# Last layer of a graph network: per-head maxima by fused sum-and-maximum on VectorE, and three maxima with PSUM operands

## What was changed

The mask product on TensorE is dropped. ScalarE makes the mask once per pair instead (in place of a bf16 copy of the turned one-hot), and VectorE takes, for each head, the sum of logits and mask and its maximum in one operation. The new maximum is formed three times: into `mn`, into PSUM (`kept`, the operand of `drop`), and into the stored maxima, where it was copied before. TensorE's gather also waits for the third.

```diff
-                    def masked(half, u):
-                        nc.tensor.matmul(p_m[:, :, :], apart[:, :], free(hot_tb[u][:, :], [0, 2], [1, PAIR * P]), start=True, stop=False, skip_group_check=True)
+                    def spread_logits(half):
                         for j in range(2):
-                            ins = nc.tensor.matmul(p_m[:, j, :], sel[:, 2 * half + j, :], a3_t[:, :], start=False, stop=True, skip_group_check=True)
+                            ins = nc.tensor.matmul(p_m[:, j, :], sel[:, 2 * half + j, :], a3_t[:, :], start=True, stop=True, skip_group_check=True)
                         ins.then_inc(m["masked"], 1)
...
+                            wait("top_kept")
                             wait("max_made")
                             wait("uv_made")
...
-                    def front_halves(u):
-                        nc.scalar.copy(hot_tb[u][:, :], hot_t[u][:, :])
+                    def front_apart(u):
+                        nc.scalar.activation(apart[u][:, :], hot_t[u][:, :], ACT.Copy, bias=-NEVER, scale=NEVER)
...
+                    def take_max(h, off):
+                        dve.sem_inc(m["dve_seen"], 1)
+                        for j in range(2):
+                            ins = nc.vector.tensor_tensor_reduce(masked[:, j, :], p_m[:, j, :], off[:, :], 1.0, -NEVER, ALU.add, ALU.max, qm[:, h + j:h + j + 1])
+                        ins.then_inc(m["max_taken"], 1)
...
-                            nc.vector.tensor_reduce(qm[:, 0:2], p_m[:, :, :], AX.X, ALU.max).then_inc(m["max_taken"], 1)
+                            take_max(0, apart[(u - 2) % 4])
...
-                            nc.vector.tensor_reduce(qm[:, 2:4], p_m[:, :, :], AX.X, ALU.max).then_inc(m["max_taken"], 1)
+                            take_max(2, apart[(u - 2) % 4])
...
                             TT(mn[:, :], top_b, qm, ALU.max).then_inc(m["max_made"], 1)
+                            TT(kept, top_b, qm, ALU.max).then_inc(m["max_kept"], 1)
                             wait("a_dots_made")
                             TT(f[:, :, AT_D:MS], dots[:, :, 0, :], dots[:, :, 1, :], ALU.add).then_inc(m["a_done"], 1)
+                            wait("max_kept")
+                            TT(drop[:, :], top_b, kept, ALU.subtract).then_inc(m["drop_made"], 1)
                             wait("max_made")
-                            TT(drop[:, :], top_b, mn[:, :], ALU.subtract).then_inc(m["drop_made"], 1)
+                            dve.sem_inc(m["dve_seen"], 1)
+                            wait("drop_made")
+                            TT(top_b, top_b, qm, ALU.max).then_inc(m["top_kept"], 1)
                             wait("logits_done")
...
-                            wait("drop_made")
-                            dve.sem_inc(m["dve_seen"], 1)
-                            nc.vector.tensor_copy(top_b, mn[:, :])
                             wait("leaky_made")
```

More of the change, by code:

```diff
@@ L2210, in stage_layer3 @@
         bins = sb("pair_bins", [1, LEAD + BIN_PAIRS], I32)
-        sel, apart = sb("sel", [P, HEADS, P], BF16), sb("apart", [P, P], BF16)
+        sel = sb("sel", [P, HEADS, P], BF16)
         wp1, wp2 = sb("wp1", [P, D]), sb("wp2", [CV, D])
@@ L2312, in _ @@
                     v.done(nc.vector.tensor_copy(ident_b[:, :], K["ident"][:, :]))
-                    v.done(nc.vector.tensor_scalar(apart[:, :], K["ident"][:, :], 1.0, NEVER, ALU.subtract, ALU.mult))
                     dve.wait_ge(w_in, 16 * (LOADS - 11))
@@ L2357, in stage_layer3 @@
             hot = four("node_onehot", [P, PAIR, P])
-            hot_t, hot_tb = four("onehot_turned", [P, PAIR * P]), four("onehot_turned_b", [P, PAIR * P], BF16)
-            pay_t = sbi("edge_rows_turned", [P, P])
+            hot_t, apart = four("onehot_turned", [P, PAIR * P]), four("apart", [P, PAIR * P])
+            pay_t, masked = sbi("edge_rows_turned", [P, P]), sbi("masked_logits", [P, 2, PAIR * P])
             msg = sbi("message", [P, PAIR, D])
@@ L2382, in stage_layer3 @@
             uv = p_r[:, :, AT_UV:AT_UV + 3 * CV].rearrange("p s (i c) -> p s i c", i=3)
-            qm = p_r[:, 0, 512 - HEADS:512]
+            qm, kept = p_r[:, 0, 512 - HEADS:512], p_r[:, 0, 512 - 2 * HEADS:512 - HEADS]
             p_t = ps("p_turn_heads_v", [P, PAIR, 512])
@@ L2399, in stage_layer3 @@
                     "logits_done", "alphas_made", "tanh_done", "gate_made", "lsum_made", "a3_made", "a3_turned", "a3_copied", "heads_done",
-                    "max_made", "drop_made", "max_gathered", "shrink_done", "ea_made", "ex_done", "sg_made", "val_made", "b_done", "z_made", "summed", "acc_done")
+                    "max_made", "max_kept", "top_kept", "drop_made", "max_gathered", "shrink_done", "ea_made", "ex_done", "sg_made", "val_made", "b_done", "z_made", "summed", "acc_done")
             twice = ("f_turned", "f_copied", "g_turned", "g_copied", "masked", "max_taken")
@@ L2540, in _ @@
                             wait("max_taken", 0, 1)
-                            masked(1, prev2)
+                            spread_logits(1)
                             wait("acc_done")
@@ L2590, in _ @@
                             wait("max_taken")
-                            masked(0, prev)
+                            spread_logits(0)
                 @block.scalar
@@ L2612, in _ @@
                     act.wait_ge(m["front_copied"], 1)
-                    front_halves(0)
+                    front_apart(0)
                     with act.Fori(0, TURNS // TURN) as it:
@@ L2650, in _ @@
                             wait("front_copied")
-                            front_halves((u + 1) % 4)
+                            front_apart((u + 1) % 4)
                             wait("sg_made")
@@ L2666, in _ @@
                     v = Steps(dve, m["steps"])
-                    for group in (pay, xg, hot, hot_t, hot_tb, F, G_, logit, axis_kept, (a3, Z, acc, shrink, mn, ea, drop)):
+                    for group in (pay, xg, hot, hot_t, apart, F, G_, logit, axis_kept, (a3, Z, acc, shrink, mn, ea, drop)):
                         for tile in group:
```

## What the kernel has to compute

```python
a = (m1_s @ W_alpha).reshape(e, H, AS_)          # H = 4 heads
a = jnp.where(a > 0, a, 0.2 * a)
a = jnp.sum(a * alpha_dot, axis=-1, keepdims=True)
amax = jax.ops.segment_max(a, dst, num_segments=n)
ex = jnp.exp(a - amax[dst])
den = jax.ops.segment_sum(ex, dst, num_segments=n)
alpha = ex / (den[dst] + 1e-16)
...
agg = jax.ops.segment_sum(alpha * h, dst, num_segments=n)
```

## Where the time went without the edit

| what | value |
|---|---|
| median of 3 runs | 10742.49 us (10736.98 to 10742.88) |
| profiled execution | 10728.52 us, span 10726.6 us |
| stretch 9000 to 9400 us: PE / DVE / ACT / POOL busy | 373.43 / 359.98 / 270.93 / 301.27 us, granted clock 1.00 |
| VectorE's wait before L2709 for TensorE's sums | 99.8 us in 324 waits |
| VectorE's wait before L2703, nothing shown | 110.6 us in 108 waits |
| TensorE's wait before L2571 for `leaky` | 65.2 us in 212 waits |
| VectorE, one-hot of 256 elements (L2686) | 414 ns |

### Profiler output for the unedited kernel

One profiled execution on the slowest core, in us unless ns is written; L12 is line 12 of the kernel. 1 busy time (PEld: TensorE's weight loads), 2 busy tenths in 40 slices (PEclk: granted clock), 3 DMA queues, 4 the chain that ended last, 5 costly groups with the idle time before them and its releaser, 6 DMA issues. The chain is left out here.

```text
span 10726.6 us, 243067 instructions
## 1 busy us (share of the span) xinstructions
PE 7974.5 (74%) x60118; PEld 5768.0 (54%) x60119; DVE 7615.8 (71%) x26426; ACT 4623.4 (43%) x15787; POOL 7136.0 (67%) x12018
## 2 busy tenths in 40 slices
PE   3322232259999688885777686899999999999997
PEld 1000000047777466654444443777777777777776
DVE  6333333368887777746555487899999999899997
ACT  0000000036666455532222100666666666666665
POOL 1777777777776677725777300777777777777775
PEclk9555556579999899978999897999999999999998
DMA  5111111023333333313333394111111111111111
GB/s 154 29 29 26 28 29 29 21 50 77 77 77 66 81 82 82 82 40 86 91 91 91 81 199 89 22 22 22 22 22 22 22 22 22 22 22 22 22 22 22
DMA packets 828472, 567.97 MB, mean 53 GB/s; under 512 B 588110, under 2 KB 763941, under 8 KB 825674
## 3 DMA queue, kind: packets, MB, share of 16 engines
q0 software_dynamic: 218720, 330.70, 12.5%
q1 hardware_dynamic: 596842, 196.50, 10.3%
q10 hardware_dynamic: 12480, 35.51, 0.9%
HBM read 482.70 MB, written 79.57 MB: 52 GB/s over the span
## 5 line engine op out<-in xcount | busy, mean ns | idle before, releaser
L2444 POOL DMA_INDIRECT l_source_rows<-node_table,l_edge_rows x866 | 853.9, 986 | 953.0 <-DMA l_edge_rows<-rows_by_dst 691.5
L585 PE MATMUL rank<-onehots,upper_h 128*128 128x427 f16 x812 | 374.4, 461 | 1375.9 <-DVE pos L536 1369.6
L535 DVE CUSTOM_DVE_ANT_0 junk<-rank,onehots 128x401 f16<-128x401 f32 x812 | 458.5, 565 | 1165.1 <-POOLq L609 1165.0
L1710 POOL DMA_INDIRECT l2s_node_rows<-node_table,l2s_edge_rows x864 | 858.0, 993 | 500.0 <-issue 262.6
L1327 POOL DMA_INDIRECT l1s_tile_rows<-node_table,l1s_tile_rows x864 | 861.1, 997 | 356.3 <-issue 252.0
L585 PEld LDWEIGHTS rank<-onehots,upper_h 128*128 128x128 f16 x812 | 81.6, 100 | 1864.4 <-DVE pos L536 1863.4
L605 POOL DMA_INDIRECT rows_by_src<-row_s,pos_i x812 | 782.1, 963 | 436.1 <-issue 432.2
L908 POOL DMA_INDIRECT l_source_rows<-node_table,l_edge_rows x880 | 882.0, 1002 | 279.3 <-issue 208.1
L605 POOL DMA_INDIRECT rows_by_dst<-row_d,pos_i x812 | 784.2, 966 | 267.5 <-issue 267.5
L1723 ACT ACTIVATE l2s_rows_by_edge<-l2s_node_rows,l2s_edge_rows 128x160 f32<-128x160 f32 x864 | 299.2, 417 | 854.6 <-DMA l2s_node_rows<-node_table,l2s_edge_rows 849.0
L976 PE MATMUL l_p_sum<-l_messages,l_node_onehot 128*128 128x384 f32 x1728 | 610.0, 496 | 8.0 <-ACT l_messages L930 3.7
(11 more groups left out here) (580 smaller groups left out, 27117.7 us busy)
## 6 DMA issues: line engine op xcount, KB each, us to landing
l_xv_by<-h_turned_l SPq DMA_DIRECT2D x120, 320.0 KB
l_source_rows<-node_table,l_edge_rows POOLq DMA_INDIRECT x1746
l_xs_by<-h_turned_l SPq DMA_DIRECT2D x40, 640.0 KB
rows_by_src<-pad_rows_s ACTq DMA_DIRECT2D x16, 1053.0 KB
l1s_tile_rows<-rows_by_src SPq DMA_DIRECT2D x216, 78.0 KB
l2s_edge_rows<-rows_by_src SPq DMA_DIRECT2D x216, 78.0 KB
l_edge_rows<-rows_by_dst SPq DMA_DIRECT2D x220, 72.0 KB, 2.1
l_edge_rows<-rows_by_dst SPq DMA_DIRECT2D x433, 36.0 KB
```

The source lines that it names most:

```text
L535: nc.vector.tensor_tensor_reduce(junk[:, t % SETS, RS], rank[:, 1, t % STREAMS, RS], hots[:, t, RS], 1.0, 0.0, ALU.mult, ALU.add, pos[:, k ...
L585: nc.tensor.matmul(to, K["upper_h"][:, way, :], hots[:, (t - STREAMS) % TPC, :], start=False, stop=False, skip_group_check=True)
L1710: pool.indirect_dma_start(xg[k][:, s, :], None, table, bass.IndirectOffsetOnAxis(ap=pay[k][:, s, S_DST:S_DST + 1].bitcast(U32), axis=0)).t ...
L2444: pool.indirect_dma_start(xg[u][:, s, :], None, K["table0"], bass.IndirectOffsetOnAxis(ap=pay[u][:, s, D_SRC:D_SRC + 1].bitcast(U32), axis ...
```

## Forecast, written ahead of the run

The last layer was taken as bound by VectorE and TensorE handing work to each other without slack; 324 turns growing 0.08 us and 108 growing 0.30 us gave 26 + 32 = 58 us, to 10800 us, range 10700 to 10890.

## On the chip

New time over old: 1.0115, so slower.

The changed kernel took 10864.31 us (median of 6 runs, 10850.79 to 10876.66) against 10739.74 us before in the same comparison: a ratio of 1.0115, with a 95% interval of 1.0102 to 1.0128, that is 124.6 us more. 10800 us had been forecast. The profiled execution took 10851.35 us, its span 10849.5 us.

The account below looks back on a forecast made before the run.

Parts of the forecast that it names:

- four fused operations instead of two reductions: VectorE, last layer: four fused operations take 1.36 us against two reductions costing about 0.60 us each, 0.15 us more.
- the stretch from `leaky` through TensorE to the first reduction: Last layer, 324 turns where VectorE waits for TensorE's sums: one dropped mask product on the path saves 0.22 us a turn.
- From the reduction to the next `leaky`: VectorE's queue in the last layer: this part of a turn grows by about 0.30 us.
- the extra maximum, `drop` and the third maximum: VectorE: extra maximum costs 0.13 us; `drop` and third maximum together cost 0.32 us where `drop` cost 0.30.
- At the loop's return: Last layer, 108 turns: each grows by 0.30 us, 32 us in all.
- The copy that went: VectorE, behind `leaky`: the 222 ns copy is credited nothing, since VectorE runs into TensorE's head products there anyway.
- The rival: VectorE's total work bounds, copy counts in full: -0.12 us a turn, 10690 us; faster by over 0.2% given 0.24.

## Review

### Why the prediction had the direction and not the size

The forecast was 58 us more: 0.08 us in each of the 324 turns inside a loop body and 0.30 us in each of the 108 at the loop's return. Measured were 124.6 us more, and by the traces 0.381 us in a turn inside a body (123 us) and -0.011 us in one at the return. The forecast's split was the reverse of what happened, so that its nearness to the measured time is partly luck.

**Main cause of the loss: four fused operations instead of two reductions.** With the plain reductions put back in the changed kernel (and the mask left out) the time fell from 10864.3 to 10750.7 us, by 113.6 of the 124.6 us. With the mask product gone and the fused operations in, but the maximum formed once as before the change, the kernel took 10819.5 us, 78 us more than before. The trace shows two costs. A pair of them holds VectorE 0.72 us against 0.60 for a reduction, and the operation behind each pair costs 0.04 us more: 0.32 us a turn, where the forecast had 0.15. The forecast had priced them at 0.34 us each from a fused operation of 401 elements in the first stage, whose accumulator read took 0.08 us, into SBUF; here the read takes 0.142 us, into PSUM. That the place it goes to makes the difference is likely and was not tested. And VectorE's wait for TensorE now sits in a semaphore instruction of its own in front of each pair: inside a body the first fused operation starts 0.466 us after the last logit product, a plain reduction 0.308 us. This 0.16 us had not been priced. No kernel takes the semaphore instruction out alone, so how the 113.6 us divide is read from the traces only.

**The step that failed: the stretch from `leaky` through TensorE to the first reduction, inside a body.** It was to shrink by 0.22 us and grew by 0.083 us. The mask product's removal did give its 0.22: of two kernels that differ in the mask products, both with three maxima and plain reductions, the one without has the reduction 0.215 us earlier. What the forecast had put at nothing ate it up: TensorE's gather waits for the third maximum ahead of its two other waits, which held the head products back by 0.15 us (0.145 us up to the reduction with the three maxima alone), and the first fused operation's later start behind its semaphore instruction cost another 0.16 us. The three sum to 0.09 us more, near the measured 0.083. The path itself was right here: each of the shifts on TensorE reached the reduction in full.

**Inside the rest of the turn two errors cancelled, which is luck.** From the reduction to the next `leaky` 0.30 us were forecast and 0.298 us measured inside a body. But the fused operations cost 0.32 us of it and not 0.15, and the extra maximum, `drop` and the third maximum, which were to cost 0.15 us, cost nothing on average (0.05 us less inside a body, 0.16 us more at the return, with them alone).

**At the loop's return** the same stretch grew by 0.334 us, near the 0.30 forecast, and the turn did not get longer. The first VectorE operation behind the return, with both inputs in SBUF, took 0.67 us beside a GpSimd operation before the change and 0.35 us after it, since it then met that operation later. This is read from the traces; no run tests it alone.

**What was missing: VectorE's SBUF operations queue behind GpSimd's.** This explains the turns at the return, and why savings ahead of the reduction did not reach the time. Two kernels with three maxima and plain reductions took 10751.6 us with the mask products and 10750.7 us without, though the reduction came 0.215 us earlier inside a body: the operations behind it that have both inputs in SBUF grew by nearly as much, some inside the bodies and some at the return. The same happened to TensorE's new wait. Putting it last gave the 0.15 us back and left the time at 10867.7 us. The sum of the dot parts, all in SBUF, then started earlier, met a GpSimd operation and ended 0.09 us behind that operation as before. With five GpSimd operations a turn taken away, for which no wait of another engine shows in the trace, the same move of the wait was worth 54 us (10850.4 to 10796.1). The Trainium skill, "SBUF — State Buffer", section "SBUF: two separate sides", says that VectorE with two SBUF inputs and a GpSimd operation that reads SBUF take one shared pair of ports in turn, each for its whole instruction. The traces agree: 350 ns for an operation of 64 elements behind GpSimd, 215 ns without.

**The small operations and the copy.** The three maxima alone, with the wait on TensorE, moved the time by 10 us, within the noise. `drop` fell from 286 to 149 ns. It had two SBUF inputs before, and those 286 ns are a mean over turns in which it ran into a GpSimd operation and turns in which it did not: with the fused operations alone it kept its two SBUF inputs and took 152 to 163 ns inside a body. The copy that went had filled a wait: from the first `leaky` operation to the second there are 0.316 us without the copy and were 0.313 us with it, both with fused operations. So crediting nothing for it was right; the reason given was the wait for TensorE's head products, but the copy stood in the second `leaky` operation's wait for the first. The parts are not additive: fused operations alone cost 78 us, the maxima alone 10, both 125. Beside the fused operations the maxima cost 45 us, and how these divide between TensorE's wait and the third maximum's own wait was not measured apart with GpSimd's products in.

The rival, that VectorE's total work is the bound and the change ends at 10690 us, fell: the copy's removal, which it counted in full, shortened nothing, and no kernel came below the time before.

### What to carry to other kernels

Price a fused operation from a row with the same destination of its accumulator, and count the accumulator read and the start of the operation behind it. Count every wait and semaphore instruction that a change puts in front of an operation that another engine releases. Check a forecast turn by turn: a mean over turns inside a loop body and at its return can come near the time when both are off. Where VectorE and GpSimd both work from SBUF, a few tenths of a microsecond saved on another engine may only move a VectorE operation with two SBUF inputs into a GpSimd one: look up what runs on GpSimd at that moment before crediting them. A local gain that does not reach the time isn't refuted by that; take the next limit away and measure it again.

### What the runs showed of the hardware

- An accumulator read into PSUM took 142 ns where one into SBUF took 0.08 us, and the 256-element one-hot behind it rose from 414 to 456 ns.
- Three waits in a row on TensorE's queue, each with a semaphore increment, began 0.151 us apart (9010.486, 9010.637 and 9010.788 us in the changed kernel's trace). Moving the one that was released last behind the two others brought the head products forward by 0.146 us.
- A semaphore instruction between VectorE's wait for TensorE and the operation started 0.154 us ahead of the operation, and the operation came 0.158 us later than one that had none in front of it (0.466 against 0.308 us after TensorE's last product, 324 turns each).
- A TENSOR_TENSOR of four elements took 149 ns with one operand in PSUM. With both in SBUF it took 286 ns in the mean of the kernel before, and 152 to 163 ns inside a body of the kernel with the fused operations alone: the difference is where it falls beside GpSimd.
